# An audio tower on 8 cores: zero products ahead of the first convolution left out, two weight loads issued later

**Profiler page.** One profiled execution on the slowest core, in us unless ns is written; L12 is line 12 of the kernel. 1 busy time (PEld: TensorE's weight loads), 2 busy tenths in 40 slices (PEclk: granted clock), 3 DMA queues, 4 the chain that ended last, 5 costly groups with the idle time before them and its releaser, 6 DMA issues.

```text
span 157.4 us, 6352 instructions; the slowest of 8 cores (155.9 to 157.4 us)
## 1 busy us (share of the span) xinstructions
PE 144.9 (92%) x2914; PEld 101.1 (64%) x2914; DVE 78.6 (50%) x161; ACT 66.1 (42%) x119; POOL 44.0 (28%) x63
## 2 busy tenths in 40 slices
PE   7999989879999997999987979979999999999991
PEld 5766654534647666978985867734645554677881
DVE  1411369995899665464344433186163813333522
ACT  4012245569515653252353332195847634344000
POOL 6002405251620605000004040007064000779720
PEclk9998888888888888888888885888888888888887
DMA  5996000000000000000000000000000000000003
GB/s 155 251 304 202 4 0 0 4 0 4 0 2 4 6 0 4 4 4 4 4 4 4 4 4 0 4 4 2 4 0 4 0 4 0 6 0 4 4 0 137
DMA packets 1211, 4.52 MB, mean 29 GB/s; under 512 B 144, under 2 KB 160, under 8 KB 1056
## 3 DMA queue, kind: packets, MB, share of 16 engines
q1 hardware_dynamic: 1184, 4.11, 8.6%
HBM read 3.59 MB, written 0.52 MB: 26 GB/s over the span
## 4 chain that ended last, share of the span: by engine, by line
PE 87%; ACT 5%; DVE 4%; issue 2%; POOL 0%; DVEq 0%; POOLq 0%
PE psum L759 12%; PE psum L772 12%; PE psum L407 8%; PE psum L449 8%; PE psum L473 7%; PE psum L611 4%; PE psum L420 4%; PE psum L458 4%; PE psum L627 3%; PE psum L574 3%; PE psum L515 3%; PE psum L785 2%; PE psum L781 2%; PE psum L546 2%; PE psum L696 2%
## 5 line engine op out<-in xcount | busy, mean ns | idle before, releaser
L327 POOL TENSOR_TENSOR st<-st,minus_half 128x8 f32<-128x8 f32 x6 | 10.6, 1759 | 57.1 <-DVE st L1243 57.1
L759 PE MATMUL psum<-staged_hats,w_up 64*64 64x512 f32 x128 | 20.6, 717 | 1.0 <-ACT early L1107 1.0
L363 POOL TENSOR_TENSOR kT<-kT,early 128x512 f32<-128x512 f32 x12 | 15.2, 1276 | 16.9 <-DVE early L1431 16.6
L1107 ACT ACTIVATE early<-psum,rest 128x512 f32<-128x512 f32 x24 | 15.2, 684 | 10.5 <-PE psum L759 10.4
L772 PEld LDWEIGHTS psum<-rest,early 128*64 128x64 f32 x384 | 13.8, 155 | 8.4 <-issue 7.4
L1431 DVE TENSOR_TENSOR early<-psum,conv_sum_gate 128x512 f32<-128x512 f32 x14 | 9.6, 690 | 16.0 <-PE psum L772 14.2
L772 PE MATMUL psum<-rest,early 128*64 128x64 f32 x384 | 15.4, 243 | 0.0
L1345 DVE TENSOR_TENSOR gate_rows<-psum,rest 128x512 f32<-128x512 f32 x10 | 6.9, 691 | 7.6 <-PE psum L611 7.6
L473 PE MATMUL psum<-early,front 128*128 128x496 f32 x16 | 9.7, 716 | 0.2 <-DVE early L1267 0.2
L1082 ACT COPY aT_XT<-psum 128x512 f32<-128x512 f32 x8 | 4.7, 587 | 10.9 <-PE psum L407 10.9
L1267 DVE SCALAR_TENSOR_TENSOR early<-delta_e_neg,first,x1T_rk_og 128x512 f32<-128x512 f32 x12 | 9.1, 786 | 0.1
(11 more groups left out here) (202 smaller groups left out, 302.8 us busy)
## 6 DMA issues: line engine op xcount, KB each, us to landing
front<-in_front SPq DMA_DIRECT2D x1, 1154.0 KB, 9.9
late<-in_x SPq DMA_DIRECT2D x2, 512.0 KB, 5.8
rest<-in_rest SPq DMA_DIRECT2D x1, 536.0 KB, 12.4
w_up<-in_up SPq DMA_DIRECT2D x1, 512.0 KB, 11.4
out<-sq_y SPq DMA_DIRECT2D x2, 256.0 KB, 2.4
first<-in_first SPq DMA_DIRECT2D x1, 268.0 KB, 2.7
b_down<-in_b_down SPq DMA_DIRECT2D x1, 8.0 KB, 12.9
```

The costliest lines, as they stand in the source:

```text
L327: nc.gpsimd.tensor_tensor(Q[q].st[:, 1, :], Q[q].st[:, 0, :], minus_half[:], ALU.pow).then_inc(S[q]["norm_rstd"], 1)
L363: nc.gpsimd.tensor_tensor(t.acc[:], t.acc[:], t.product[:, e % 2, :], ALU.add).then_inc(S[q]["added"], 1)
L759: last = mm(bank(q, k)[dup[b], :], w_up[dup[a], e, b * HALF:(b + 1) * HALF], Q[q].xnT[dup[a], :], start=True, stop=True)
L1107: activation(Q[q].hid[e % HID_SLOTS][a], bank(q, UP_BANKS[n % len(UP_BANKS)]), ACT.Gelu, bias=b_up[:, e:e + 1]).then_inc(S[q]["act_done"], 1)
```

**Starting point.**

| | before |
|---|---|
| median of 3 runs (lowest to highest) | 159.6 us (159.09 to 160.7) |
| profiled execution, its own time | 159.16 us |
| its span, slowest core (all cores) | 157.4 us (155.9 to 157.4) |
| TensorE busy / weight loads | 144.9 us (92%) / 101.1 us |
| VectorE, ScalarE, GpSimd busy | 78.6, 66.1, 44.0 us |
| chain that ended last | TensorE 87%, ScalarE 5%, VectorE 4%, issue 2% |
| mean granted TensorE clock of the cores | 0.817 to 0.827 |
| loads, issue to landing | first 2.7, x 5.8 (median of 2), front 9.9, rest 12.4, w_up 11.4 us |
| group 0's rows (x1T) copied | 21.2 us, 0.59 us long |
| group 0's keys (kt) made | 39.2 us, 0.69 us long |
| first read of w_up | 98.6 us |

**Computes.**

```python
h = relu(einsum('blfd,fd,fdk->blk', windows, filt, W_k) + b_k)      # 8 taps, 128 -> 64
h = h + attn(layernorm(h))      # mixes, low-rank gates, scan over time:
#   S = S * dec_t + (S @ -kk_t) * b_t + v_t * k_t ;  o_t = S @ r_t
h = h + ffn(layernorm(h))       # top_k(logits, 2), softmax, gelu(xn @ W1[e] + b1) @ W2[e] + b2
```

**Change tried.** The zero products and the function that makes them are taken out; TensorE's first work is the convolution. On SyncE, the load of `rest` waits until ScalarE has copied group 0's normalised rows (`x1T_ready`), and the loads of `w_up` and `b_down` behind it wait until VectorE has made group 0's scaled keys (`kt_ready`).

```diff
-WARM_COLS = 1344
-LATE_WARM_COLS = 512
...
             sp.dma_start(front[:], weights["front"]).then_inc(front_loaded, 16)
+            sp.wait_ge(S[0]["x1T_ready"], nth(0, "x1T_ready"))
             sp.dma_start(rest[:], weights["rest"]).then_inc(rest_loaded, 16)
+            sp.wait_ge(S[0]["kt_ready"], nth(0, "kt_ready"))
             sp.dma_start(w_up[:], weights["up"].rearrange("p (e h) -> p e h", e=EXPERTS)).then_inc(up_loaded, 16)
             sp.dma_start(b_down[0:2 * EXPERTS, :], weights["b_down"]).then_inc(up_loaded, 16)
...
-            def keep_warm(columns):
-
-                for at in range(0, columns, 2 * P):
-                    n = min(2 * P, columns - at)
-                    mm(bank(0, 0)[:, 2 * P:2 * P + n], zeros[:, 0:P], zeros[:, 0:n], start=True, stop=True)
-
...
             pe.wait_ge(zeroed, 1)
-            keep_warm(WARM_COLS)
             pe.wait_ge(first_loaded, 16)
-            keep_warm(LATE_WARM_COLS)
             conv(0, 2, range(0, 3))
```

**Estimate beforehand.** TensorE was taken to bound the kernel where the change acts. The convolution ending near 16.2 us instead of 15.0, partly given back by a later clock fall, left some 0.7 us net: 160.3 us, range 159.1 to 161.7.

**After the run.** The kernel now needs 6.7% less time.

The changed kernel takes 149.29 us (median of 4 runs, 148.41 to 149.62) against 159.6 us: a ratio of 0.933, 95% interval 0.929 to 0.938. The forecast was 160.3 us.

The account below looks back on a forecast made before the run.

Parts of the forecast that it names:

- The convolution starts 1.2 us sooner but slowly, and group 0 falls behind: First convolution on TensorE: starts about 1.2 us sooner, at the lower clock level, and ends near 16.2 us, not 15.0.
- The slow start: First convolution: until the clock rises, instructions take 0.206 us each, so about 26 of 73 are done slowly.
- the sooner start: First convolution, at 7.12 us before: without the zero products it starts about 1.2 us sooner, x having been there at 5.93 us.
- The rise to the upper level: TensorE's clock in the first convolution: rises some 5.5 us after the first work, thus near 11.4 us.
- The convolution's stage: Group 0's first convolution, 73 instructions: ends near 16.2 us in place of 15.0.
- The fall of the clock to 0.81 belongs to some 10 us after the first work and moves to about 16 us: TensorE's granted clock: the fall moves to about 16 us, so some instructions behind the stage keep the full clock.
- The moved loads cost nothing: Later loads of rest and expert weights: should cost nothing, being released well before their first reads at 42.6 and near 98 us.
- Nothing behind absorbs the delay: Stages after the first convolution: the net lateness of some 0.7 us is not absorbed by anything behind it.
- the 0.7 us: Net lateness after the first convolution: its later end, less the part given back by a later fall of the clock.

**Why the prediction was wrong.**

The main cause of the 10 us: in the kernel before, the granted TensorE clock of some or all cores falls to 0.81 about 4.4 us into the first convolution, while the loads still move some 300 GB/s, and stays there for the remaining 145 us. In the changed kernel it stays at 1.00 but for short dips. TensorE's busy time drops by 19.9 us, 6.0 of them the zero products and 13.9 the clock (net of the slower start), and 9.6 us of that reach the span (157.4 to 147.8 us). What removes the fall is leaving out the zero products: that alone gave 150.17 us with no core at 0.81 in four executions, while the later loads alone gave 159.87 us with cores at 0.81 in five of six.

Point by point:

- *The convolution starts 1.2 us sooner but slowly, and group 0 falls behind.* The slow start and the delay held; the sooner start did not. It was read from the core on which x landed earliest of the eight (5.93 us; the others up to 6.92), and on the slowest core of the changed kernel the convolution began at 7.16 us, no sooner than before. The rise to the upper level, forecast near 11.4 us as 5.5 us after the first work, came between 11 and 12 us, but from a start 1.2 us later than assumed, so some 4 to 5 us after it: two misses that cancelled, which is luck. The convolution's stage, forecast to end 1.2 us late, ended its first 68 instructions 1.7 us late, and group 0's rows were copied 0.9 us late.
- *The fall of the clock to 0.81 belongs to some 10 us after the first work and moves to about 16 us.* This is the step that failed. The prediction read the fall as something that comes with time at work and cannot be avoided; the trace of the kernel before showed it in the middle of the loads, and that was not weighed. In the changed kernel the fall did not move, it did not come: no core was at 0.81 in four executions. With the convolution held at its full rate but begun near 19 us, behind the last load, no core fell in four executions (158.7 us, less than the kernel before in spite of nearly 12 us of delay). With it begun near 9 us beside the loads, cores fell in all four (162.48 us), one 4.3 us after its convolution began. With it begun at 16 to 17 us but more loads put beside it, cores fell in four of five (167.25 us); with it held until every load had landed, about as late, in none of two (156.94 us).
- *What the zero products do to this.* By themselves they bring no fall: 12 us of them beside the loads left the clock at 1.00. They bring TensorE to its full rate by 7.1 us, so the convolution runs at it in the thick of the loads. In the changed kernel it passes that time at half the rate, and reaches the full one as x and front have landed. That the loads beside it are what matters is supported, but not shown. With zero products and loads beside the full rate, cores fell in 34 of 36 executions; with zero products and the loads over, in none of six. Without zero products but with loads beside the full rate, they fell in only one of seven: with the zero products out and all loads issued at once, the cores ran at the full rate beside the loads for some 2 to 6 us, and none fell in four executions. So the zero products do something more, and what that is stays open.
- *The moved loads cost nothing.* Nothing contradicts it: the masks were first read at 44.0 us, 3.2 us after the keys, as before (42.6 us, 3.4 after the keys), and the load of rest took 3.8 us. What they bring is not settled: 149.29 us with both parts and 150.17 us with the zero products out alone were not timed side by side.
- *Nothing behind absorbs the delay.* At equal clock this held too. On one chip the cores of the kernel before that stayed near 1.00 had a median span of 144.85 us (30 cores), and those of the kernel with the zero products out 146.15 us (32 cores): the zero products were worth some 1.3 us to a core whose clock did not fall. That is near the 1.2 us that the stage alone was forecast to lose; the 0.7 us counted on a later fall that would give part of it back, and no fall came. The kernel's time never showed it, as the slowest core always had fallen.

The Trainium skill (TensorE: Matmul & The Clock Gate, section Seeing it yourself) states a peak-current limit that takes a whole die to 13/16 of the clock once three of its cores run dense matmuls, holds it while that load lasts, and is not tripped by zero operands. The granted 0.81 agrees with that level, and the zero products at 1.00 agree too. By that rule alone the changed kernel would have run at 0.81 as well, about 160 us. Here its eight cores ran the same products without a fall to 0.81 in all four executions, and in the kernel before the low cores came in pairs, in some executions one pair alone, and not by whole dies. The measurement decides.

Left open: why the fall is a matter of chance. With the zero products kept and only the later loads moved, 4.4 us of convolution beside 318 GB/s passed without it once in six executions, and 7 us of it, reached without zero products and with four more loads, passed in two of three. One rival stands: that the cores must reach the convolution's full rate almost together. Each core's time is known only from the start of its own span, but by that time the cores did so within 0.67 and 0.81 us in the two profiled executions that fell (the kernel before, and zero products until x of group 1 had landed). In the seven profiled ones without a fall they lay 0.95 us apart or more: 1.6 us in both kernels whose convolution waited until the loads were over, and some 4.5 us (about 9 to 13.5) with the zero products out and the loads early. So the spread of the cores sorts all nine profiled executions, which the loads alone do not: four of those without a fall had loads beside the full rate. No run here changed the spread alone. That the cause is current, or anything else behind the granted clock, no run here can show.

**What to carry to other kernels.**

Read the granted clock by stretches before summing anything on TensorE, and ask what was going on beside it when it fell: a fall in the first 12 us may be paid for until the end. Work that brings TensorE to its full rate early can cost more than it saves: here, with the first real products then running beside the bulk of the loads, 1.3 us saved against 10 lost. Judge such a change by each core's clock and span, since one pair of cores that fell sets the time.

**What the runs showed of the hardware that was not expected.**

- The fall outlives what went with it: loads ended near 15 us, 0.81 lasted to 157 us. The changed kernel, which passed its start without it, never showed it in four executions (mean clocks 0.977 to 1.00).
- It takes pairs of neighbouring cores: in 21 executions of the kernel before, 2, 4, 6 or 8 cores, never one of a pair alone (0 and 1, 2 and 3, 4 and 5, 6 and 7).
- The granted clock reads 1.00 while TensorE, without work ahead of the convolution, runs it at half its rate (17 instructions in 3.4 us instead of 33), but it shows a later drop (0.57 from 32 to 36 us). The count of instructions in a stretch is the surer sign.
